# Lookup of experts by product keys: half of a weighted one-hot made by ScalarE in 128 small multiplications, and three pieces of VectorE's work moved within its step

### What is the reference?

```python
q = gate @ wq.T                                        # gate = rmsnorm(x) * gamma
sim = einsum('pbnhd,hkpd->pbnhk', q, keys)
sx, ix = top_k(sim[0], 16); sy, iy = top_k(sim[1], 16)
scores, pk = top_k((sx[..., :, None] + sy[..., None, :]).reshape(B, N, 8, 256), 16)
indices = take_along_axis(ix[..., :, None] * 64 + iy[..., None, :], pk)
h = einsum('bnd,bnhkd->bnhk', xn, table_down[indices])
h = gelu(h) * softmax(scores)
out = einsum('bnhk,bnhkd->bnd', h, table_up[indices])
...
x = x + s * silu(out)
```

### What was edited?

The lower half of B is no longer made by VectorE from a spread copy of the lower weights (`wlX`). VectorE writes the plain one-hot into the lower half of B and the upper half from it; ScalarE then multiplies the lower half in place, token by token, with the token's lower weight as its scale (`wlT`, 128x128): the first 64 tokens after the exponential, the other 64 in eights after each Gelu of the next step. TensorE's picks wait for that. The gate of tile i-3 moves behind the key search of `find`, the residual behind `rise`, and the softmax of tile i stands between the weight products 4 to 7 of the same step, one instruction after each.

```diff
--- before.py
+++ after.py
@@ -1365,7 +1365,7 @@
     e, den = t.sb("e", [P, PH, TOP]), t.sb("den", [P, PH])
     wgt = t.sb("wgt", [P, P])
     rowX, colX = t.sb("rowX", [P, P, RL], F16), t.sb("colX", [P, P, JL], F16)
-    whT, whX, wlX = t.sb("whT", [P, P], F16), t.sb("whX", [P, P, JL], F16), t.sb("wlX", [P, P, JL], F16)
+    whT, whX, wlT = t.sb("whT", [P, P], F16), t.sb("whX", [P, P, JL], F16), t.sb("wlT", [P, P])
     A = t.sb("A", [P, P, P], F16)
     B = t.sb("B", [P, 2, P, JJ], F16)
     G = t.sb("G", [P, JJ, P])
@@ -1395,6 +1395,8 @@
     c_turn = Count(mem, "choice_transposed", 1)
     c_tc = Count(mem, "choice_copied", 1, 1)
     c_ab = Count(mem, "one_hots_made", 1)
+    c_upper = Count(mem, "upper_columns_made", 1)
+    c_lower = Count(mem, "lower_columns_made", 1)
     c_h = Count(mem, "down_summed", NH)
     c_g = Count(mem, "gelu_done", NH, 2)
     c_p = Count(mem, "weights_spread", NP)
@@ -1511,6 +1513,7 @@
                     mm(ps_wl, m.scaled[:, MINUS, :], whT[:, :], start=False, stop=True).then_inc(c_turn.sem, 1)
                 if finish:
                     wait(pe, c_ab, i - 2, 1)
+                    wait(pe, c_lower, i - 2, 1)
                     pick(i - 2, 0, 2)
                 if keys:
                     wait(pe, c_past, i, 1)
@@ -1543,6 +1546,11 @@
                 wait(act, c_val, i - 1, 1)
                 nc.scalar.copy(S[:, :, :], ps_s[:, :].rearrange("p (g k) -> p g k", k=KEYS)).then_inc(c_S.sem, 1)
 
+            def lower_columns(lo, hi):
+                for k in range(lo, hi):
+                    last = nc.scalar.activation(B[:, 1, k, :], B[:, 1, k, :], ACT.Copy, scale=wlT[:, k:k + 1])
+                return last
+
             def step(i, peeled):
                 keys, spread, finish, ahead, close = stages(i, peeled)
                 if finish:
@@ -1551,6 +1559,8 @@
                         wait(act, c_h, i - 2, g + 1)
                         nc.scalar.activation(G[:, g * HB:(g + 1) * HB, :], ps_h[g % 2][:, :, :],
                                              ACT.Gelu).then_inc(c_g.sem, 1)
+                        last = lower_columns((NH + g) * P // (2 * NH), (NH + g + 1) * P // (2 * NH))
+                    last.then_inc(c_lower.sem, 1)
                 if spread:
                     wait(act, c_wt, i - 1, 1)
                     nc.scalar.copy(whT[:, :], ps_w).then_inc(c_wh.sem, 1)
@@ -1565,12 +1575,16 @@
                     nc.scalar.copy(colX[:, :, :], ps_t[:, 1, :].unsqueeze(2).broadcast_to([P, P, JL]))
                     wait(act, c_wh, i - 1, 1)
                     nc.scalar.copy(whX[:, :, :], whT[:, :].unsqueeze(2).broadcast_to([P, P, JL]))
-                    nc.scalar.copy(wlX[:, :, :], ps_wl.unsqueeze(2).broadcast_to([P, P, JL])).then_inc(c_tc.sem, 1)
+                    nc.scalar.copy(wlT[:, :], ps_wl).then_inc(c_tc.sem, 1)
                 if ahead:
                     copy_sims(i + 1)
                 if keys:
                     wait(act, c_top, i, 1)
                     nc.scalar.activation(e[:, :, :], e[:, :, :], ACT.Exp).then_inc(c_e.sem, 1)
+                if spread:
+                    wait(act, c_tc, i - 1, 1)
+                    wait(act, c_upper, i - 1, 1)
+                    lower_columns(0, P // 2)
                 if finish:
                     wait(act, c_o, i - 2, 1)
                     wait(act, c_fin, i - 2, 0)
@@ -1601,11 +1615,15 @@
             vec.wait_ge(zeroed, 1)
             ch = Chain(vec, chain)
 
-            def weigh(i):
+            def weigh(i, between):
 
                 wait(vec, c_e, i, 1)
-                ch.link(v.tensor_reduce(den[:, :], e[:, :, :], AXX, ALU.add))
-                ch.link(v.reciprocal(den[:, :], den[:, :]))
+                ch.start(v.tensor_reduce(den[:, :], e[:, :, :], AXX, ALU.add))
+                between(FILLED + 1)
+                ch.wait()
+                ch.start(v.reciprocal(den[:, :], den[:, :]))
+                between(FILLED + 2)
+                ch.wait()
                 v.tensor_tensor(wgt[:, :].rearrange("p (n k) -> p n k", n=PH), e[:, :, :],
                                 den[:, :].unsqueeze(2).broadcast_to([P, PH, TOP]), ALU.mult).then_inc(c_dec.sem, 1)
 
@@ -1613,7 +1631,7 @@
                 wait(vec, c_second, i, 1)
                 v.tensor_scalar(high[:, :], ps_t[:, 2, :], float(JJ), None, ALU.is_ge).then_inc(c_high.sem, 1)
 
-            def find(i, fill, split_before):
+            def find(i, fill, split_before, gated, added):
 
 
 
@@ -1638,6 +1656,7 @@
                     last = v.max_index(out=idx[:, g, 8:16], in_max=val[:, g, 8:16], in_values=S[:, g, :])
                 ch.link(last)
                 vec.sem_inc(c_val.sem, 1)
+                gated()
                 ch.start(v.tensor_copy(key[:, :, 1:, :].rearrange("p s a h -> p s h a"),
                                        idx[:, :, :].rearrange("p (s h) a -> p s h a", s=2)))
                 for a, n, rows in ((0, 16, 1), (1, 8, 1), (2, 5, 1), (3, 4, 1), (4, 3, 1), (5, 2, 3), (8, 1, 8)):
@@ -1648,6 +1667,7 @@
                 ch.link(last)
                 v.tensor_tensor(rise[:, :, :, :], key[:, :, 1:, :], key[:, :, 0:TOP, :],
                                 ALU.subtract).then_inc(c_rise.sem, 1)
+                added()
                 split_before()
                 vec.sem_inc(gates, 1)
                 for h in range(PH):
@@ -1702,11 +1722,10 @@
                 wait(vec, c_p, i - 1, NP)
                 runs = lambda half: B[:, half, :, :].rearrange("p t (g j) -> p t g j", j=JL)
                 over_runs = lambda w: w[:, :, :].unsqueeze(2).broadcast_to([P, P, JJ // JL, JL])
-                ch.link(v.tensor_tensor(runs(0), over_runs(colX),
+                ch.link(v.tensor_tensor(runs(1), over_runs(colX),
                                         m.iota[:, 0:JJ].rearrange("p (g j) -> p g j", j=JL).unsqueeze(1).broadcast_to(
                                             [P, P, JJ // JL, JL]), ALU.is_equal))
-                ch.link(v.tensor_tensor(runs(1), runs(0), over_runs(wlX), ALU.mult))
-                v.tensor_tensor(runs(0), runs(0), over_runs(whX), ALU.mult)
+                v.tensor_tensor(runs(0), runs(1), over_runs(whX), ALU.mult).then_inc(c_upper.sem, 1)
                 for k in range(0, P, P // 4):
                     last = v.tensor_tensor(
                         A[:, k:k + P // 4, :].rearrange("p t (g r) -> p t g r", r=RL),
@@ -1715,15 +1734,16 @@
                             [P, P // 4, P // RL, RL]), ALU.is_equal)
                 last.then_inc(c_ab.sem, 1)
 
-            def combine(i):
-
+            def apply_gate(i):
                 wait(vec, c_oc, i, 1)
                 wait(vec, c_rows, i, 32)
                 v.tensor_tensor(s1[:, :], s1[:, :], gate[:, :], ALU.mult).then_inc(c_fin.sem, 1)
+
+            def add_residual(i):
                 wait(vec, c_fin, i, 1)
                 v.tensor_tensor(x1[:, :], x1[:, :], s1[:, :], ALU.add).then_inc(c_fin.sem, 1)
 
-            WEIGH, FIND, SPREAD = 2, 13, 2
+            WEIGH, FIND, SPREAD = 2, 13, 1
             FILLED = 4
 
             def part(f, tile, base, links, *more):
@@ -1736,22 +1756,22 @@
                 keys, spread, finish, ahead, close = stages(i, peeled)
 
                 full = WEIGH + FIND + SPREAD
-                base = 0 if isinstance(i, int) and i == 0 else i * full + (FIND - full)
-                if spread:
-                    base = part(weigh, i - 1, base, WEIGH)
+                base = 0 if isinstance(i, int) and i == 0 else i * full - SPREAD
                 fill = lambda g: apply(i - 2, g, g + 1) if finish else None
-                if close:
-                    combine(i - 3)
+                gated = lambda: apply_gate(i - 3) if close else None
+                added = lambda: add_residual(i - 3) if close else None
                 split_before = lambda: split(i - 1) if spread else None
                 if keys:
-                    base = part(find, i, base, FIND, fill, split_before)
-                elif spread:
+                    base = part(find, i, base, FIND, fill, split_before, gated, added)
+                    fill(FILLED)
+                    base = part(weigh, i, base, WEIGH, fill)
+                    fill(NP - 1)
+                else:
+                    gated()
+                    added()
                     split_before()
-                if finish and not keys:
-                    for g in range(FILLED):
+                    for g in range(NP):
                         fill(g)
-                if finish:
-                    apply(i - 2, FILLED, NP)
                 if spread:
                     part(spread_out, i - 1, base, SPREAD)
```

### Where does the old version spend its time?

The page is one execution under the profiler, slowest core; times in us unless marked ns, Lnnn a source line. Parts: engine busy times, 40 slices in busy tenths (PEclk is TensorE's granted clock), DMA queues, the critical chain, the costliest instruction groups (busy, mean ns, idle before and its releaser), DMA issues. The chain is left out here.

```text
span 4594.2 us, 89967 instructions
## 1 busy us (share of the span) xinstructions
PE 3929.9 (86%) x31231; PEld 2469.0 (54%) x31231; DVE 3414.3 (74%) x11060; ACT 2010.6 (44%) x2321; POOL 120.2 (3%) x142
## 2 busy tenths in 40 slices
PE   5899366999989998999899984788888888888888
PEld 4788242333333333333333343677777777777778
DVE  4122455878777777877787855999999999989995
ACT  2011121676757676766566641233333333333332
POOL 1100220000000000000000000000000000000000
PEclk8899686999999999999999996888888888888889
DMA  2588623001010101010101021000000000000000
GB/s 107 208 291 294 202 78 77 1 1 17 1 17 1 17 1 17 1 17 1 17 1 17 1 100 60 9 13 14 13 13 11 11 11 11 11 11 15 12 12 11
DMA packets 95357, 197.87 MB, mean 43 GB/s; under 512 B 16192, under 2 KB 75880, under 8 KB 81768
## 3 DMA queue, kind: packets, MB, share of 16 engines
q1 hardware_dynamic: 84448, 168.40, 11.9%
q0 software_dynamic: 4608, 12.59, 0.8%
q10 hardware_dynamic: 6048, 13.63, 0.8%
HBM read 154.74 MB, written 39.85 MB: 42 GB/s over the span
## 5 line engine op out<-in xcount | busy, mean ns | idle before, releaser
L1070 DVE TENSOR_REDUCE mxc<-sq 128x1 f32<-128x512 f32 (+2 forms) x2394 | 1440.9, 642 | 402.7 <-PE sq L1116 320.6
L999 ACT ACTIVATE pT<-st,abias_pair 128x1024 f32<-128x1024 f32 (+1 forms) x1159 | 1178.9, 1063 | 594.9 <-PE st L1131 459.8
L1116 PE MATMUL sq<-ka,qa 128*128 128x512 f16 (+2 forms) x2394 | 869.7, 374 | 99.5 <-DVE mxc L1070 33.2
L1116 PEld LDWEIGHTS sq<-ka,qa 128*128 128x128 f16 x2394 | 232.3, 97 | 932.4 <-DVE mxc L1070 811.2
L1131 PE MATMUL st<-qa,ka 128*128 128x512 f16 (+1 forms) x2318 | 679.6, 369 | 29.0 <-issue 29.0
L1151 PE MATMUL o<-pT,vpair 128*32 128x512 f32 (+1 forms) x4624 | 594.4, 583 | 0.0
L1529 PE MATMUL ps_up<-arena,G 128*128 128x256 f32 x2048 | 530.4, 428 | 25.1 <-DVE G L1697 25.1
L1529 PEld LDWEIGHTS ps_up<-arena,G 128*128 128x128 f32 x2048 | 444.5, 219 | 101.5 <-DVE G L1697 28.5
L1488 PE MATMUL ps_down<-xh_t,arena 128*128 128x128 f32 x4096 | 471.5, 277 | 5.5 <-ACT G L1552 5.5
L1488 PEld LDWEIGHTS ps_down<-xh_t,arena 128*128 128x128 f32 x4096 | 465.4, 193 | 13.0 <-ACT G L1552 11.5
L1577 ACT ACT_TABLE_LOAD x32 | 41.1, 1283 | 699.2 <-PE ps_up L1529 699.1
(11 more groups left out here) (250 smaller groups left out, 4269.8 us busy)
## 6 DMA issues: line engine op xcount, KB each, us to landing
w<-in_w SPq DMA_DIRECT2D x80, 1024.0 KB
kq<-halves SPq DMA_DIRECT2D x8, 1024.0 KB, 3.9
ka<-kq SPq DMA_DIRECT2D x54, 128.0 KB
qa<-kq SPq DMA_DIRECT2D x54, 128.0 KB
sorted_x<-blank SPq DMA_DIRECT2D x5, 1024.0 KB, 9.0
xs<-sorted_x SPq DMA_DIRECT2D x40, 128.0 KB
sorted_y<-y ACTq DMA_DIRECT2D x40, 128.0 KB, 1.7
x_rows<-in_x SPq DMA_DIRECT2D x4, 1024.0 KB, 9.8
```

Of the source, the lines that this page charges most:

```text
L999: nc.scalar.activation(pT[s % 4][:, :, q0:], st[:, s % 2, :, q0:], ACT.Exp, bias=abias[u][:, hd, kt:kt + 1]).then_inc(c_exp.sem, 1)
L1070: nc.vector.tensor_reduce(mxc[:, hd, a, k:k + 1], sq[:, n % 2, 0:w], AXX, ALU.max).then_inc(c_max.sem, 1)
L1116: last = mm(sq[:, n % 2, 0:w], m.qa[uu][hd][:, q:q + P], m.ka[uu][:, k * QB:k * QB + w], start=True, stop=(k < b))
```

### What were the times without the change?

| | |
|---|---|
| median of the runs | 4601.21 us |
| the profiled execution, its span | 4596.0 us, 4594.2 us |
| one step of the lookup (from one store's issue to the next) | 54.6 us |
| busy in 500 us of steady lookup (3500 to 4000): TensorE, VectorE, ScalarE | 430.77, 454.99, 174.18 us |
| TensorE's granted clock in one step: from 3687 to 3719.2 / from 3723.9 to 3739.5 / from 3740.5 | 1.00 / 0.50 / 1.00 |
| ScalarE's table loads in a step (Exp, Silu, Gelu) | 3 of 1.28 us |

### Did it help?

The kernel now needs 1.1% more time.

The changed kernel takes 4649.88 us (median of 4 runs, 4647.45 to 4650.84), the kernel before 4599.67 us in the same comparison: a ratio of 1.0109, with a 95% interval of 1.0091 to 1.0126. It is slower by about 50 us, 1.1%, and the forecast was 4650 us.

A forecast was written before the change was run, and what follows sets the result against it. VectorE sets the 54.6 us step; ScalarE's 128 multiplications were to take back its gain and release TensorE's offset sum about 2 us later. Steps of about 56 us, 1.5 us more, over 32 some 48 us: 4650 us, range 4550 to 4730.

The forecast's parts named there:

- The price of one multiplication: On ScalarE: each 128x32 multiplication with a scale from memory takes an estimated 0.20 us, 26 us a step.
- The wait that moves: At VectorE's split: VectorE comes about 5 us early and waits for TensorE's sum, so its gain is taken back.
- The threshold: ScalarE's pauses: at 0.15 us or less apiece multiplications fit, the step loses 1 to 2 us, about 4550 us; faster 0.28.
- TensorE's clock may stay up: On TensorE: with its pause shorter the clock may stay up, part of the faster case of about 4550 us.
- The step: One lookup step per tile: about 56 us in place of 54.6 us, 1.5 us more.
- The number of steps: In the lookup: the added time per step counts over 32 steps, some 48 us in all.
- near 5 us a step could be gained: On VectorE: the 2.29 us multiplication, the 2.52 us gate wait and most of the softmax chain go, if nothing else ends last.

### Why the prediction came out right, and where its sum was off

**The main cause.** The change puts 128 multiplications of 128x32 with a scale from memory on ScalarE, and they cost about 146 us: with 126 of them left out the kernel takes 4503.66 us, with all of them 4649.88 us, and the kernel before 4599.67 us. They delay the gate and stretch the time between the Gelus, and TensorE's sums and VectorE's split come later. The new order of VectorE's work is a gain: with it alone, and VectorE making the lower half itself, the kernel takes 4511.03 us, 1.8% less than before. So the change is a gain of 85 us (4595.97 us before, measured beside the order alone) and, on top of it, a loss of 139 us (from 4511.03 to 4649.88, in different comparisons).

**The price of one multiplication: right.** I had put it at 0.20 us, from activations of 256 elements with a scale from memory, 0.40 us apart. Measured: 0.212 us, a run of 64 in 13.65 us. With a constant for the scale, 0.119 us. The Trainium skill, "ScalarE: Activation LUTs", section "What ACT_TABLE_LOAD costs", gives an activation with constant scale and bias as 186 ns plus 0.833 ns an element, 93 ns more for each operand with one number a partition, and an overlap of 93 ns between neighbours; for 32 elements that is an estimate of 0.213 us with such a scale and 0.120 us without. The traces agree with both.

**The wait that moves: right.** The forecast was that VectorE, rid of 2.29 us and of the wait for the gate, would come about 5 us early to its split and wait there for a sum that TensorE makes behind the down-products. It waits 5.78 us there, where it hadn't waited at all. The gate was to slip by about one us and slips by 1.1 (its table load 18.2 us after the up-product's start, 17.1 before); the sum was to come 2 to 3 us later and comes 3.5 (35.0 after 31.5). With VectorE's old order and the multiplications on ScalarE, the same time is spent at the gate (6.0 us a step in place of 2.5) and the kernel takes 4649.38 us, as with the whole change: where ScalarE ends last, VectorE's order doesn't matter.

**The threshold: right in place, too small in size.** I said that under 0.15 us apiece the multiplications would fit the pauses, and that the kernel would then take about 4550 us. With a constant for the scale they fit and it takes 4501.00 us; with five of them behind each Gelu in place of eight and VectorE making the rest, 4505.07 us. Once they fit, the steps gather at 51.2 us, 3.3 us under the step of before, and not 1 to 2. The reason that I gave beside it, that TensorE's clock may stay up behind a shorter pause, is not borne out: with the constant the pause before the offset sum is 2.48 us in place of 4.70, and the up-product takes 16.76 us in place of 16.96.

**The step: mis-sized.** I forecast 1.5 us more a step; it is 1.13 us (55.58 after 54.46). Up to TensorE's offset sum the forecast holds: about 2 us later was said, and in the step read above it starts 46.6 us after the up-product's start where it was 44.9, 1.7 us later (1.6 in the mean). From there to the next up-product I took the time as unchanged, 9.8 us; it is 8.9 in that step and 9.3 in the mean. VectorE now waits for that sum with its products before it already made, and so has less to do behind it.

**The number of steps: wrong.** I multiplied by 32. Only 29 of the steps are whole. The last two have no key search for VectorE to do, and they cost 17.1 us together where my sum had 3. With the multiplications left out they cost 3.6 us more than before, so about 13 us of this are the multiplications'. At the start the profiles differ by 4.5 us, which may be scatter. The two errors nearly cancel: 32.7 + 17.1 + 4.5 = 54.3 us between the spans of the two profiles (50.2 between the medians), for a forecast of 49 us. That 4650 was met within a microsecond is luck on top of a right mechanism.

**What I left out.** I had written that near 5 us a step could be gained if nothing else ended last. Something does: with ScalarE's part for nothing a step still takes 51.19 us and the chain that ended last is TensorE's (22% of the span, VectorE 9%). Against the new order alone, taking the 2.29 us off VectorE is then worth 7 to 9 us in all, and even that isn't clear of the noise.

### What carries over to other kernels?

Work moved to an idle engine has to fit the pause it is put in, piece by piece: five multiplications of 0.21 us behind each Gelu fit its 1.19 us and the kernel took 4505.07 us, eight did not and it took 4598.23 us, though ScalarE was busy only a third of the time before. Not all of that is the pause: the same eights cost 28.5 us where VectorE makes no part of B's lower half, and the rest goes with TensorE's clock, which is below full in 26 of 29 up-products of the 4598.23 us kernel and in 6 of this one. Price many small instructions by the distance of their starts in a row of the same form, the operands' kind included. And when a change does two things, time each alone: here one is worth 85 us, and the other loses more.

### What did the runs show that I had not expected?

The scale's place in memory is nearly half of the price of a small activation: 0.212 us from start to start with it, 0.119 us with a constant, all else the same.

TensorE's granted clock falls in every version around the offset sum, and not only in a long pause. From the kernel with the constant scale, by stretch (length, TensorE's busy time and instructions, granted clock, share of the DMA engines, GB/s): the pause before the offset sum, that sum with the picks, and the up-product in two parts:

```profile
3719.70:3722.16 2.46, 0.00 (x1) 1.00 0.00 0
3722.20:3731.00 8.80, 6.75 (x208) 0.54 0.00 0
3731.00:3740.00 9.00, 8.88 (x29) 0.69 0.00 0
3740.00:3747.70 7.70, 7.70 (x37) 1.00 0.00 0
```

The clock is at 2.4 GHz through a pause of 2.46 us and falls to 1.2 GHz behind it for most of the next 8.80 us (0.54 in the mean), among small products with 2 us of gaps, and the up-product pays 16.76 us for what takes 14.08 at the full clock.

Steps of very different make gather at the same two lengths: 54.61 us in the kernel before and in the one with eight behind each Gelu, 51.2 us with the constant scale, with no multiplications and with five. Within the kernel with eight both occur, and the up-product, by its clock, is most of what differs. But its clock alone doesn't set the length: at 51.2 us it takes 16.76 us with the constant scale or with no multiplications, 15.7 us in most steps with five behind each Gelu, and 14.08 us in most steps of the order alone (51.28 us). So a small saving can show as next to nothing (a mean step of 51.19 us after 51.50) or as three us (51.15 after 54.30). No run here tells why the steps settle there; that is open.
